# Attention score products with the queries' high and low parts stacked in 64 rows each

## What was changed

The queries of two heads (64 feature rows) are laid in `q_s` as 64 rows of high parts and 64 rows of low parts, for the pair of the upper heads and the pair of the lower heads of a chunk. `k_bd` holds four kinds of block-diagonal keys of 128 columns (two heads) to meet them: high or low keys against the high queries, high keys against the low queries. Each pair's scores are two matmuls of 128 columns with the same weights, so a chunk takes four of 128 columns and a tile sixteen. `q_split` becomes two instructions of 64 partitions and 512 columns per chunk on ScalarE and on VectorE; half of them write to other partitions than they read. The keys' copy in DRAM has a new layout, stored with six transfers instead of four. In ScalarE's steps some pieces change places.

```diff
--- before.py
+++ after.py
@@ -45,6 +45,11 @@
 PER_BLOCK = 16
 PART = PER_BLOCK // 4
 HI, LO = 0, 1
+UPPER, LOWER = slice(0, P // 2), slice(P // 2, P)
+K_KINDS = ((UPPER, 0, LO, UPPER), (UPPER, 1, HI, UPPER), (UPPER, 2, HI, LOWER),
+           (LOWER, 0, HI, UPPER), (LOWER, 1, HI, LOWER), (LOWER, 2, LO, LOWER))
+PAIR_KINDS = ((1, 0), (2, 3))
+PAIR_HALVES = ((UPPER, LOWER), (LOWER, UPPER))
 S_BUFS = 3
 WARM_UP = 32
 LOOPED = 4
@@ -87,7 +92,7 @@
 
 def build(nc, xT, ctxT, w1, w2, wqT, wkT, wvT, woT, cols, rows, out):
 
-    k_scr = nc.dram_tensor("k_scr", (BATCHES, P, 2, CHUNKS, KEYS), F32, kind="Internal").ap()
+    k_scr = nc.dram_tensor("k_scr", (P, 3, CHUNKS, BATCHES, KEYS), F32, kind="Internal").ap()
     v_scr = nc.dram_tensor("v_scr", (BATCHES, KEYS, 2, D), F32, kind="Internal").ap()
     ctx_scr = nc.dram_tensor("ctx_scr", (BATCHES, P, CHUNKS, 2 * KEYS), F32, kind="Internal").ap()
     h_scr = nc.dram_tensor("h_scr", (2, BLOCK, D), F32, kind="Internal").ap()
@@ -111,7 +116,7 @@
 
         ctx_b = sb("ctx_b", [P, CHUNKS, 2, KEYS], F32R)
         cw_b = sb("cw_b", [P, 2, D], F32R)
-        k_bd = sb("k_bd", [P, 2, CHUNKS, GROUP * KEYS], F32R)
+        k_bd = sb("k_bd", [P, 4, CHUNKS, 2 * KEYS], F32R)
         v_bd = sb("v_bd", [P, 2, CHUNKS, 2, P], F32R)
 
         xf = sb("xf", [P, CHUNKS, BLOCK])
@@ -251,9 +256,10 @@
             def load_k(batch):
                 for g in range(GROUP):
                     rows_g = slice(g * HEAD_DIM, (g + 1) * HEAD_DIM)
+                    first_kind, col = g // 2, g % 2 * KEYS
                     sp.dma_start(
-                        k_bd[rows_g, :, :, g * KEYS:(g + 1) * KEYS].rearrange("p l c n -> p (l c) n").bitcast(F32),
-                        k_scr[batch, rows_g, :, :, :].rearrange("p l c n -> p (l c) n")).then_inc(k_in, 16)
+                        k_bd[rows_g, first_kind:first_kind + 3, :, col:col + KEYS].rearrange("p s c n -> p (s c) n").bitcast(F32),
+                        k_scr[rows_g, :, :, batch, :].rearrange("p s c n -> p (s c) n")).then_inc(k_in, 16)
 
             def load_v(batch):
                 for a in range(2):
@@ -306,9 +312,8 @@
             load_w("wo", woT)
             sp.dma_start(bcast[:, :, :], rows).then_inc(rows_in, 16)
             sp.wait_ge(kv_lo, K_PARTS)
-            for b in range(BATCHES):
-                sp.dma_start(k_scr[b, :, :, :, :].rearrange("p l c n -> p (l c) n"),
-                             k_out[:, :, :, b * KEYS:(b + 1) * KEYS].rearrange("p l c n -> p (l c) n").bitcast(F32)).then_inc(k_scr_out, 16)
+            for dst, kind, l, src in K_KINDS:
+                sp.dma_start(k_scr[dst, kind, :, :, :].rearrange("p c b n -> p c (b n)"), k_out[src, l, :, :].bitcast(F32)).then_inc(k_scr_out, 16)
             for b in range(BATCHES):
                 for l in (HI, LO):
                     sp.dma_start(ctx_scr[b, :, :, l * KEYS:(l + 1) * KEYS],
@@ -319,7 +324,7 @@
                 sp.dma_start(xf[:, c, :], xT[c * P:(c + 1) * P, BLOCK:2 * BLOCK]).then_inc(x1_in[c], 16)
 
             sp.wait_ge(zeroed, 2)
-            sp.wait_ge(k_scr_out, 16 * BATCHES)
+            sp.wait_ge(k_scr_out, 16 * len(K_KINDS))
             load_k(0)
             sp.wait_ge(ctx_scr_out, 2 * 16 * BATCHES)
             sp.wait_ge(kv_lo, SETUP_PARTS)
@@ -515,9 +520,11 @@
 
             def score_products(st, d, t, banks):
                 for g in range(CHUNKS):
-                    cols = slice(g % 2 * GROUP * KEYS, (g % 2 + 1) * GROUP * KEYS)
-                    mm = split_products(banks[g // 2][:, cols], lambda l, k: q_s[:, l, g, t * P:(t + 1) * P],
-                                        lambda l, k: k_bd[:, l, g, :], [0], True, True)
+                    for pair, kinds in enumerate(PAIR_KINDS):
+                        col = (2 * (g % 2) + pair) * 2 * KEYS
+                        for kind in kinds:
+                            mm = pe.matmul(banks[g // 2][:, col:col + 2 * KEYS], q_s[:, pair, g, t * P:(t + 1) * P], k_bd[:, kind, g, :],
+                                           start=kind == kinds[0], stop=kind == kinds[1])
                 mm.then_inc(scores, PART)
 
             def probs_T(st, t):
@@ -754,7 +761,8 @@
 
             def q_split(st, d, c):
                 act.wait_ge(q_proj, st.at(d, PART * (c + 1)))
-                act.activation(q_s[:, HI, c, :], q_ps[c], ACT.Identity, bias=bias[:, 1, c:c + 1]).then_inc(q_hi, PART)
+                for pair, (hi, _) in enumerate(PAIR_HALVES):
+                    act.activation(q_s[hi, pair, c, :], q_ps[c][hi], ACT.Identity, bias=bias[hi, 1, c:c + 1]).then_inc(q_hi, PART // 2)
 
             def scores0(st, d):
 
@@ -821,18 +829,15 @@
                 for c in range(3):
                     h_bias(st, 1, c)
                 q_split(st, 1, 2)
+                probs_T_hi(st, 3)
                 if prev:
                     normalise(st, -1, 2)
-                probs_T_hi(st, 3)
-                if prev:
                     normalise(st, -1, 3)
+                q_split(st, 1, 3)
                 h_bias(st, 1, 3)
                 if st.last_but_one:
-                    q_split(st, 1, 3)
                     return
-                x_split(st, 2, (0, 1))
-                q_split(st, 1, 3)
-                x_split(st, 2, (2, 3))
+                x_split(st, 2, range(CHUNKS))
                 for c in range(CHUNKS):
                     attended_hi(st, c)
                 scores0(st, 2)
@@ -950,7 +955,7 @@
             context_hi(K_PARTS + 1, v_out[:, HI, 1, :], out_ps[0])
             probs0_T(first, 1)
             act.wait_ge(ctx_scr_out, 2 * 16 * BATCHES)
-            act.wait_ge(k_scr_out, 16 * BATCHES)
+            act.wait_ge(k_scr_out, 16 * len(K_KINDS))
             act.wait_ge(kv_mm, SETUP_PARTS)
             split_hi("wo")
             run_steps(act, step)
@@ -993,8 +998,9 @@
                                   act_s[:, HI, CHUNKS - 1, :].bitcast(F32), ALU.subtract).then_inc(h_lo_last, PER_BLOCK)
 
             def q_split(st, d, c):
-                dve.wait_ge(q_hi, st.at(d, PART * (c + 1)))
-                biased_lo(q_s[:, LO, c, :], q_ps[c], bias[:, 1, c:c + 1], q_s[:, HI, c, :]).then_inc(q_lo, PART)
+                for pair, (hi, lo) in enumerate(PAIR_HALVES):
+                    dve.wait_ge(q_hi, st.at(d, PART * c + PART // 2 * (pair + 1)))
+                    biased_lo(q_s[lo, pair, c, :], q_ps[c][hi], bias[hi, 1, c:c + 1], q_s[hi, pair, c, :]).then_inc(q_lo, PART // 2)
 
             def attended_lo(st, c):
                 dve.wait_ge(att_hi, st.at(0, PART * (c + 1)))
```

## What the kernel has to compute

```python
# layer 0: one head; x is (4, 1024, 512), ctx is (4, 64, 512)
attn = softmax(einsum('bsd,btd->bst', x, ctx))
ti = einsum('bst,btd->bsd', attn, ctx)
h = tanh(concat([x, ti], -1) @ trans_W + trans_b) + x
# layer 1: 16 heads of 32 features
Q, K, V = (split_heads(a) for a in (h @ Wq.T + bq, ctx @ Wk.T + bk, ctx @ Wv.T + bv))
attn = softmax(einsum('bhqd,bhkd->bhqk', Q, K) / sqrt(32))
o = merge_heads(einsum('bhqk,bhkd->bhqd', attn, V)) @ Wo.T + bo
out = layernorm(h + o) * gamma + beta
```

## The kernel as it stood

| | |
|---|---|
| time, median of 3 | 468.33 us (467.91 to 468.35) |
| profiled execution | 467.71 us, span 465.6 us |
| TensorE matmuls busy | 449.4 us, 97% of the span, 2340 instructions |
| TensorE weight loads busy | 375.6 us, 81%, 2340 instructions |
| VectorE, ScalarE, GpSimd busy | 364.7, 240.1, 232.9 us (78%, 52%, 50%) |
| score products recorded (`sc_ps<-k_bd,q_s`) | 360, 48.0 us busy, mean 283 ns |

### Its profile

How to read it: one execution, slowest core, us unless ns; L and a number is a source line. 1 busy time by engine, 2 the same in 40 slices (tenths; PEclk the granted TensorE clock), 3 DMA queues, 4 the chain that set the end, 5 groups by cost and what they waited for, 6 DMA issues and landing times.

```text
span 465.6 us, 7329 instructions
## 1 busy us (share of the span) xinstructions
PE 449.4 (97%) x2340; PEld 375.6 (81%) x2340; DVE 364.7 (78%) x527; ACT 240.1 (52%) x385; POOL 232.9 (50%) x236
## 2 busy tenths in 40 slices
PE   8999998999999999999999999999999999999991
PEld 7888787788887888788887888878887888888780
DVE  5884797769885897769886798668886798788977
ACT  6664636832478126841468135851469225755541
POOL 2031066321568337681558428681458517653586
PEclk9999999999999999999999999999999999999997
DMA  7999047531042540526033350526024350047013
GB/s 268 349 297 231 10 109 163 181 73 20 2 123 81 132 96 12 178 67 152 0 79 124 107 118 0 158 90 158 1 49 156 98 106 2 23 144 197 1 45 136
DMA packets 58268, 50.44 MB, mean 108 GB/s; under 512 B 23680, under 2 KB 40832, under 8 KB 58240
## 3 DMA queue, kind: packets, MB, share of 16 engines
q1 hardware_dynamic: 58240, 50.09, 38.5%
HBM read 28.58 MB, written 20.97 MB: 106 GB/s over the span
## 4 chain that ended last, share of the span: by engine, by line
PE 76%; DVE 7%; SPq 5%; issue 3%; ACT 3%; DMA 3%; POOL 1%; DVEq 0%; ACTq 0%; POOLq 0%
PE acc L408 26%; PE out_ps L408 25%; PE sc_ps L408 13%; PE pT_ps L529 4%; PE pT_ps L443 2%; SPq L310 2%; DMA r<-w 2%; DMA xf<-xT 1%; PE acc L485 1%; PE acc L486 1%; SPq L314 1%; ACT pT_s L780 1%; DVE pT_s L1053 1%; SPq L282 1%; DVE xf L1202 1%
## 5 line engine op out<-in xcount | busy, mean ns | idle before, releaser
L1319 POOL TENSOR_TENSOR s<-s,rden 128x1024 f32<-128x1024 f32 x28 | 58.1, 2076 | 127.9 <-DVE rden L1048 127.9
L408 PE MATMUL acc<-x_s,w_s 128*128 128x512 f32 x384 | 96.2, 398 | 0.0
L408 PE MATMUL out_ps<-wo_s,act_s 128*128 128x512 f32 x360 | 91.3, 399 | 0.5 <-DVE act_s L982 0.4
L408 PEld LDWEIGHTS acc<-x_s,w_s 128*128 128x128 f32 x384 | 70.4, 188 | 15.4
L408 PEld LDWEIGHTS out_ps<-wo_s,act_s 128*128 128x128 f32 x360 | 65.6, 188 | 14.5 <-issue 0.6
L774 ACT ACTIVATE s<-s 128x1024 f32<-128x1024 f32 x28 | 29.7, 1062 | 75.3 <-DVE s L1037 75.3
L408 PEld LDWEIGHTS sc_ps<-k_bd,q_s 128*128 128x128 f32 x360 | 46.8, 190 | 3.6 <-DVE q_s L982 1.0
L408 PE MATMUL out_ps<-act_s,wq_s 128*128 128x512 f32 x192 | 48.2, 400 | 0.3 <-DVE act_s L992 0.3
L408 PE MATMUL sc_ps<-k_bd,q_s 128*128 128x256 f32 x360 | 48.0, 283 | 0.5 <-DVE q_s L982 0.5
L408 PE MATMUL acc<-act_s,wq_s 128*128 128x512 f32 x192 | 47.9, 398 | 0.0
L1342 POOL TENSOR_TENSOR r<-r,bcast 128x512 f32<-128x512 f32 x28 | 36.5, 1304 | 20.8 <-ACT r L796 20.8
(11 more groups left out here) (166 smaller groups left out, 758.7 us busy)
## 6 DMA issues: line engine op xcount, KB each, us to landing
h_scr<-h_turn SPq DMA_DIRECT2D x32, 256.0 KB, 4.8
r<-h_scr SPq DMA_DIRECT2D x28, 256.0 KB, 2.8
out<-r SPq DMA_DIRECT2D x28, 256.0 KB, 2.0
xf<-xT SPq DMA_DIRECT2D x6, 1024.0 KB, 5.5
xf<-xT SPq DMA_DIRECT2D x8, 256.0 KB, 4.9
cw_b<-cw_scr SPq DMA_DIRECT2D x6, 256.0 KB, 3.9
hf<-w SPq DMA_DIRECT2D x4, 256.0 KB, 3.9
h_turn<-wkT SPq DMA_DIRECT2D x4, 256.0 KB, 5.7
```

Source lines behind the costliest of these rows:

```text
L408: mm = pe.matmul(out_ap, stat(a, k), mov(b, k), start=first and k == ks[0] and j == 0, stop=last and k == ks[-1] and j == 2)
L1319: pool.tensor_tensor(p, p, rden[:, t, :].unsqueeze(2).to_broadcast((P, HEADS, KEYS)), ALU.mult).then_inc(p_norm, PART)
```

## Measured

The edit cost 5.9% of the run time.

| | before | after |
|---|---|---|
| time, median | 468.12 us (467.82 to 468.35) | 495.68 us (495.44 to 496.16) |
| ratio | | 1.059 (95% interval 1.0577 to 1.0603) |
| span of the profiled execution | 465.6 us | 493.6 us |
| TensorE matmuls busy | 449.4 us (97%), 2340 | 464.2 us (94%), 2468 |
| ScalarE busy | 240.1 us, 385 instructions | 264.1 us, 417 instructions |

The change costs 27.6 us. The 128 added matmuls are the four more per tile, the 32 added instructions of ScalarE and VectorE the second halves of the query splits.

A forecast was written before the change was run, and what follows sets the result against it. The prediction took TensorE to bound the kernel where the change acts. It summed 468.3 us, +2 for the products and +10 for the later x splits to about 480 us, range 460 to 498, with slower at 0.69.

The forecast's parts named there:

- +2 us for the products: TensorE's score products, sixteen of 128 columns per tile: put between 8.3 us less and 15 us more, about +2 us.
- +10 us for a later split of x: ScalarE's x splits start some 3.1 us later; the layer 0 scores end 1.7 us later in six steps, 10 us.
- The case that it gave for the other side: Weight loads hide fully, products cost about 60 ns, saving 15 us; ScalarE delay costs half: 458 us; chance of faster 0.24.
- A short product costs between 73 and 119 ns: TensorE's score products: 73 ns like layer 0 probability transposes, 1.17 us a tile, up to 119 ns, 1.90 us a tile.
- A third fewer streamed columns do not pay here: TensorE's score products: columns fall by a third, but each still loads its own 128x128 weights; about +2 us.
- Two half instructions cost ScalarE as much as two whole ones, 0.63 us each: ScalarE's query splits: each becomes two instructions of as many columns, 0.63 us each.
- The delay reaches TensorE by the x splits, GpSimd's low parts of x and the layer 0 scores: First x split 3.1 us later, GpSimd's low parts end near 259.2, layer 0 scores near 259.7 instead of 258.0.
- That path was taken for the only one: ScalarE's added halves delay TensorE through x splits and GpSimd's low parts, 10 us; no other waiting path was priced.

## Review

### Why the prediction was right in its direction and wrong in its size

The change made the kernel slower, 468.12 to 495.68 us, for two separate reasons. The larger is the query split: cutting each one into two instructions on ScalarE and VectorE, in the changed order of ScalarE's pieces and with the products of before, made the kernel 18.4 us slower (486.31 us), because TensorE then waited in every step for what stands behind the added instructions in ScalarE's queue. The other is TensorE: the sixteen short products alone made it 9.9 us slower (477.79 us), because each is paced by the load of its 128x128 weights.

The prediction was 480 us, +12, from +2 us for the products and +10 us for a later split of x; its range ended at 498. Both terms were too small, and nothing made up for it. The case that it gave for the other side, 458 us, lay below its own range.

- **A short product costs between 73 and 119 ns: right as bounds, mis-sized as a term.** Measured 108 ns, near the upper end, +9.6 us for 32 tiles where +2 was put. A clue was in the trace of before: the transposes of the layer 0 probabilities, which gave the 73 ns, had weight loads of 141 ns, the score products 190. With the weights cut to 64 columns the products' loads lasted 138 ns and the pace fell to 57 ns; with the moving columns cut to 64 and the weights left whole it stayed at 107 ns. So the longer load was the price, and placing the term near the middle of the bounds let a price of another kind of load weigh in. The recorded length of a load is no price by itself, though: the same trace has float32 transposes with loads of 140 ns that went every 109 ns (eight in 0.87 us).
  The Trainium skill, in "TensorE: Matmul & The Clock Gate", section "LDWEIGHTS (loading the stationary operand)", gives the time of a load in ns as the number of weight columns divided by 1.2, so 107 ns for 128 and 53 ns for 64. The pace of the products agrees: 107 to 108 ns and 57 ns; the fp32r transposes, also with 128 columns of weights, went every 73 ns, below it. By that rule the products would have come out at 16 x 107 ns = 1.71 us a tile, an estimate from that page; the trace has 1.73.
- **A third fewer streamed columns do not pay here: right.** The tile's products rose from 1.43 to 1.73 us.
- **Two half instructions cost ScalarE as much as two whole ones, 0.63 us each: right in kind, too small.** Two whole splits of 128 partitions took ScalarE's queue 1.14 us (from 243.53 to the next instruction at 244.67), 0.57 each; four halves of 64 partitions took 2.83 us, 0.71 each. Half the partitions shortened nothing.
- **The delay reaches TensorE by the x splits, GpSimd's low parts of x and the layer 0 scores, which read them, 1.7 us in six steps, 10 us: the right path, but this term failed in its size.** Measured against TensorE's second twelve query products, the first x split came 3.7 us later, not 3.1 (9.48 us behind their start before, 13.18 after). The layer 0 scores then ended 0.85 us after GpSimd's low parts, where the prediction had some 0.5. So they ended 2.6 us later in each of five steps, 13.0 us.
- **That path was taken for the only one: this left out some 3 us.** The same ScalarE queue holds, between the query splits, the copy of the fourth transposed tile of probabilities, and the products with the values can't begin before VectorE has its low parts. After the change TensorE waited 1.5 to 1.6 us for them in each of seven steps, 10.8 us. In five of the steps this wait lies inside the 2.6 us: the chain of waits goes round it, by the x splits, which would have held TensorE as long without it. That is argued from the chain; no run takes this wait alone away. In the first and the last step it counts by itself, 1.5 us each. The kernel before had little to spare there: VectorE's low parts end at 250.35, and the products begin at 250.55 (ScalarE, VectorE and TensorE of one step of the kernel before: start, length, what):

```profile
240.77 3.05 PE L408 MATMUL out_ps<-act_s,wq_s 128*128 128x512 f32 x12
...
244.67 1.94 ACT L792 ACTIVATE hf<-hf,bias 128x512 f32<-128x512 f32 x3
...
248.01 1.01 ACT L780 CAST pT_s<-pT_ps 128x1024 fp32r<-128x1024 f32 x1
...
249.12 1.23 DVE L1053 TENSOR_TENSOR pT_s<-pT_ps,pT_s 128x1024 fp32r<-128x1024 f32 x1 [0.86 <-ACT pT_s L780]
...
250.55 2.93 PE L408 MATMUL sc_ps<-pT_s,v_bd 128*128 128x512 f32 x12
```

- **The changed order of ScalarE's pieces is not the cause.** Alone it cost 2.0 us (469.84 us). With the halves in the old order the kernel took 490.64 us, 4.3 us more than with them in the new one: there the x splits were in time, the wait for the probabilities was 15.8 us in all, and in two steps the clock fell behind it.

The two parts add up: 9.9 + 18.4 = 28.3 us against 27.6 measured. Which of ScalarE's and VectorE's halves does it is not shown by a run of its own; in five steps the chain of waits has only ScalarE and GpSimd between the first query half and the layer 0 scores.

### What to carry to other kernels

Price a matmul by its weight load too, and not by its streamed columns alone: with a new 128x128 fp32r stationary operand a product took 234 ns here at 512 columns (twelve in 2.81 us) and 119 at 256, but 108 at 128 and 107 at 64, so replacing three products of 256 columns by four of 128 added time. Cutting an instruction of 128 partitions into two of 64 doubled the instructions without shortening them: on ScalarE 0.71 us each against 0.57, on VectorE 0.77 against 0.70. When an engine that works in program order gets more work in a packed stretch, list everything behind it in its queue and check each reader's slack in order. And do not add up the waits of the engine that stands: a wait ahead of a longer delay is part of it, as the chain of waits shows.

### What the runs showed of the hardware

A load of 128x64 weights was recorded with 138 ns and let a product go every 57 ns; one of 128x128 with 191 ns and 107 ns. The fp32r transposes, with 128x128 loads of 141 ns, went every 73 ns, the float32 ones, with 140 ns, every 109 ns, so a transpose does not price a product, nor does the recorded length of a load alone.

With the query splits in halves and ScalarE's old order, TensorE waited 2.34 to 2.44 us in the same place of six steps. Behind two of these waits the granted clock was 0.63 and 0.68 on average over the next 4.6 and 4.3 us, that is partly the lower level of 1.2 GHz, and twelve products took 4.59 and 4.25 us. Behind the other four it was 1.00 and they took 3.00 to 3.02 us. After the waits of 1.5 to 1.6 us in that place of the changed kernel, and of the kernel with halves in the new order, it was 1.00 and twelve took 2.98 to 3.06 us. So the length of the wait alone did not decide whether the clock fell; what did, no run shows.
